# Later weight pieces, early gate and up columns, and reordered score products in a two-layer gated cross-attention kernel

**Trace summary.** One profiled execution on the slowest core, in us unless ns is written; L12 is line 12 of the kernel. 1 busy time (PEld: TensorE's weight loads), 2 busy tenths in 40 slices (PEclk: granted clock), 3 DMA queues, 4 the chain that ended last, 5 costly groups with the idle time before them and its releaser, 6 DMA issues. The chain is left out here.

```text
span 1650.6 us, 26125 instructions
## 1 busy us (share of the span) xinstructions
PE 1535.9 (93%) x9128; PEld 1394.1 (84%) x9128; DVE 1142.7 (69%) x2766; ACT 817.8 (50%) x1701; POOL 415.4 (25%) x552
## 2 busy tenths in 40 slices
PE   6978899999999999999999999999879879789798
PEld 5978889989988998988998998898757669767598
DVE  5467468758767866897888888877558969536612
ACT  3332764663573484476467357438546521346411
POOL 3242204202211220320320210456017500347000
PEclk9999899999999999999999999999989999999999
DMA  7757123223223313412322321222184339133343
GB/s 233 210 152 206 43 60 112 72 60 92 63 62 91 93 43 80 123 37 57 110 76 47 85 76 43 52 82 81 46 283 141 136 119 352 46 118 99 153 176 103
DMA packets 139086, 177.97 MB, mean 108 GB/s; under 512 B 54386, under 2 KB 104818, under 8 KB 137442
## 3 DMA queue, kind: packets, MB, share of 16 engines
q1 hardware_dynamic: 138802, 176.22, 35.3%
q10 hardware_dynamic: 144, 0.00, 0.0%
HBM read 134.12 MB, written 44.06 MB: 108 GB/s over the span
## 5 line engine op out<-in xcount | busy, mean ns | idle before, releaser
L170 POOL TENSOR_TENSOR keep_c_lo<-keep_home,keep_c_hi 128x256 fp32r<-128x256 f32 x192 | 137.4, 746 | 745.1 <-ACT keep_c_hi L982 490.6
L1186 DVE TENSOR_TENSOR a_p_lo<-a_ps,a_p_hi 128x400 fp32r<-128x400 f32 x384 | 219.0, 571 | 129.2 <-ACT a_p_hi L996 125.9
L1070 DVE TENSOR_REDUCE keep_home<-a_ps 100x2 f32<-100x512 f32 x392 | 254.0, 679 | 32.9 <-PE a_ps L1314 28.5
L992 ACT ACTIVATE a_ps<-a_ps 128x400 f32<-128x400 f32 (+1 forms) x416 | 204.1, 491 | 63.4 <-PE a_ps L33 63.4
L996 ACT ACTIVATE a_p_hi<-a_ps 128x400 fp32r<-128x400 f32 (+1 forms) x416 | 209.7, 504 | 42.3 <-PE a_ps L1383 5.4
L946 ACT ACTIVATE a_k_hi<-a_ps 96x256 fp32r<-96x256 f32 (+1 forms) x288 | 109.0, 378 | 171.7 <-PE a_ps L33 168.2
L1600 POOL TENSOR_TENSOR t_c_lo<-keep_home,t_c_hi 128x256 fp32r<-128x256 f32 (+1 forms) x168 | 113.3, 712 | 248.9 <-ACT t_c_hi L1593 167.8
L1314 PE MATMUL a_ps<-a_k_hi,keep_q_ring_hi 96*100 96x256 f32 (+1 forms) x896 | 168.1, 276 | 6.8 <-ACT a_k_hi L946 2.8
L31 PE MATMUL a_ps<-keep_c_hi,keep_wkv 128*128 128x256 f32 x576 | 168.8, 293 | 5.1 <-PEq L349 5.1
L1060 DVE TENSOR_TENSOR a_k_lo<-a_ps,a_k_hi 96x256 fp32r<-96x256 f32 (+1 forms) x288 | 121.3, 421 | 73.8 <-ACT a_k_hi L946 67.3
L31 PE MATMUL a_ps<-keep_q_ring_hi,a_k_hi 97*128 97x400 f32 (+1 forms) x416 | 152.4, 366 | 17.5 <-DMA keep_q_ring_hi<-a_tmax 10.6
(11 more groups left out here) (297 smaller groups left out, 3564.9 us busy)
## 6 DMA issues: line engine op xcount, KB each, us to landing
keep_home<-in_ctxT SPq DMA_DIRECT2D x40, 512.0 KB, 4.5
keep_home<-in_ctxT SPq DMA_DIRECT2D x16, 1024.0 KB, 6.6
t_c_hi<-f_hi_scratch SPq DMA_DIRECT2D x20, 768.0 KB, 5.7
t_c_lo<-f_lo_scratch SPq DMA_DIRECT2D x20, 768.0 KB, 7.3
f_hi_scratch<-keep_home SPq DMA_DIRECT2D x30, 256.0 KB, 2.9
f_lo_scratch<-keep_home SPq DMA_DIRECT2D x30, 256.0 KB, 4.1
keep_home<-in_ctxT SPq DMA_DIRECT2D x8, 840.0 KB, 7.1
keep_home<-recip_scratch SPq DMA_DIRECT2D x32, 150.0 KB, 2.7
```

The costliest lines, as they stand in the source:

```text
L170: last = nc.gpsimd.tensor_tensor(keep["c_lo"][:, slot, k, 0:n], keep["raw"][:, k, 0:n], keep["c_hi"][:, slot, k, 0:n].bitcast(F32), ALU.su ...
L992: nc.scalar.activation(bank, bank, ACT.Exp, scale=scale).then_inc(exp_done, 1)
L1070: nc.vector.tensor_reduce(maxima[:, heads[0]:heads[-1] + 1, at], ps[0:T, S0 + n % 3, 0:len(heads) * keys].rearrange("p (h k) -> p h k", h= ...
L1186: nc.vector.tensor_tensor(low[rows, s % RING, :], ps[rows, S0 + s % S_BANKS, 0:G * T], p_hi[rows, s % RING, :].bitcast(F32), ALU.subtract) ...
```

**Old kernel.**

| | before |
|---|---|
| median of 3 runs | 1653.83 us (1648.68 to 1662.54) |
| the profiled execution's own time | 1652.45 us |
| its span | 1650.6 us |
| mean granted clock of TensorE | 0.976 |
| PE busy | 1535.9 us (93%) |
| DVE busy | 1142.7 us (69%) |
| ACT busy | 817.8 us (50%) |
| POOL busy | 415.4 us (25%) |
| DMA | 177.97 MB, mean 108 GB/s |

**Task.**

```python
x = x + tanh(g_xattn[0]) * L0_xattn(layernorm(x), ctx)   # 16 heads, 4 key/value heads, head size 96
x = x + tanh(g_ffn[0])   * L0_ffn(layernorm(x))          # 4 streams, 50 Sinkhorn steps, one 128x128 product
x = x + tanh(g_xattn[1]) * L1_xattn(layernorm(x), ctx)   # one head over raw features
x = x + tanh(g_ffn[1])   * L1_ffn(layernorm(x))          # SwiGLU, 512 -> 1376 -> 512

def L1_xattn(text, features):        # "the features' attention"
    Q = text @ Wq.T + bq;  K = features @ Wk.T + bk
    return softmax(Q @ K.T / sqrt(512)) @ features

def L1_ffn(x):
    up = x @ W_up.T
    gate = silu(x @ W_gate.T)
    return (gate * up) @ W_down.T
```

**Change tried.**

- `W_SKIP`: each weight piece is loaded, split and stored three places later in the schedule of five places a batch.
- The waits for the stores of the last rows and of the weight pieces move from the end of the first attention's block to the start of SyncE's work in the next block.
- The twelve score products of a bank of features are ordered by part (high by high, high features by low queries, low features by high queries) and no longer by k; each part waits only for what it reads.
- In the first half's attention, ScalarE's table load is left out and it rounds the features' first bank before the first exponential; VectorE splits the features at other places between the Sinkhorn steps, and `SIDE_START` steps are gone.
- At the end of each half's attention, the transpose of the third batch's rows comes ahead of the last three weighted sums, and gate and up of the first two hidden chunks are computed there for the first three batches (columns 0 to 299); the feed-forward block computes only columns 300 to 399 of these two chunks.

```diff
-W_PER_BATCH = 5
+W_PER_BATCH, W_SKIP = 5, 3
@@ attend_context, SyncE
+        keep["rows_stored"], keep["weights_stored"] = stored, f_stored
...
                 def weights_at(b, i):
-                    if W_PER_BATCH * b + i <= 3 * NFC:
-                        next_weights(W_PER_BATCH * b + i)
+                    if 0 <= W_PER_BATCH * b + i - W_SKIP <= 3 * NFC:
+                        next_weights(W_PER_BATCH * b + i - W_SKIP)
...
                 store(B - 1, yn_ready, yn[:, :, :].rearrange("p n c -> p (n c)"), io["yn_4"])
-                sp.wait_ge(stored, 48 * B + 64)
-                sp.wait_ge(f_stored, 32 * 3 * NFC)
@@ attend_context, GpSimd
                 def split_weights(b, i):
-                    n = W_PER_BATCH * b + i
-                    if n < 3 * NFC:
+                    n = W_PER_BATCH * b + i - W_SKIP
+                    if 0 <= n < 3 * NFC:
@@ Late
-SCORE_PRODUCTS = [(k, part) for k in range(NK) for part in range(3)]
+SCORE_PRODUCTS = [(k, part) for part in (0, 2, 1) for k in range(NK)]
...
         for i in products:
             k, part = SCORE_PRODUCTS[i]
+            if i == NK and c == 0:
+                pe.wait_ge(self.qs_ready, b + 1)
+            if i == 2 * NK:
+                pe.wait_ge(self.c_ready, NSB * b + (c + 1))
             if i == 0:
-                pe.wait_ge(self.c_ready, NSB * b + (c + 1))
+                pe.wait_ge(self.c_hi_ready, NSB * b + (c + 1))
                 if c == 0:
-                    pe.wait_ge(self.qs_ready, b + 1)
+                    pe.wait_ge(self.qs_hi_ready, b + 1)
...
+    def gate_or_up(self, pe, i, j, cols):
+        n = FC[i % NFC][1]
+        hi, lo = (self.inner(self.weights(c, i)) for c in self.flat_c)
+        for k in range(NK):
+            mm = split_product(pe, self.ps[0:n, self.G0 + 2 * (i % 2) + j, cols], hi[:, j, k, 0:n], lo[:, j, k, 0:n],
+                               self.xnT[0][:, k, cols], self.xnT[1][:, k, cols], k == 0, k == NK - 1)
+        return mm
+
+    def early_gate_or_up(self, pe, half, f, j):
+        i = NFC * half + f
+        pe.wait_ge(self.raw_in[f % W_RING], self.raw_count(i))
+        pe.wait_ge(self.xnT_ready, self.turn_count(HB * half + HB - 2) + 1)
+        if half:
+            pe.wait_ge(self.h_lo_ready, i - 1)
+        self.gate_or_up(pe, i, j, EARLY_COLS)
+
     def gate_up(self, pe, half, f):
...
         for j in range(2):
-            for k in range(NK):
-                mm = split_product(pe, ps[0:n, self.G0 + 2 * (i % 2) + j, 0:HALF], hi[:, j, k, 0:n], lo[:, j, k, 0:n],
-                                   self.xnT[0][:, k, :], self.xnT[1][:, k, :], k == 0, k == NK - 1)
+            mm = self.gate_or_up(pe, i, j, LATE_COLS if f < 2 else slice(0, HALF))
         mm.then_inc(self.gu_done, 1)
...
+EARLY_COLS, LATE_COLS = slice(0, HALF - T), slice(HALF - T, HALF)
@@ attend_half, SyncE
             if half == 0:
+                sp.wait_ge(keep["rows_stored"], 48 * B + 64)
+                sp.wait_ge(keep["weights_stored"], 32 * 3 * NFC)
@@ attend_half, ScalarE
-            nc.scalar.preload_act_table_set("natural_log_exp_and_others")
-            if half == 0:
+            if half:
+                nc.scalar.preload_act_table_set("natural_log_exp_and_others")
+            else:
                 t.take_queries(act, first)
+                t.round_features(act, first, 0)
                 t.sk.exponentials(nc, act, SK_EXP)
-                t.round_features(act, first, 0)
+                t.round_features(act, first, 1)
                 t.sk.exponentials(nc, act, SK_LN)
-                t.round_features(act, first, 1)
+                t.round_features(act, first, 2)
                 t.sk.exponentials(nc, act, SK_EXP2)
-                t.round_features(act, first, 2)
@@ attend_half, VectorE
                 t.split_queries(dve, first)
+                t.split_features(dve, nc.vector, first, 0)
                 t.sk.softmax_rows(nc, dve, SK_SUMS)
-                t.split_features(dve, nc.vector, first, 0)
+                t.split_features(dve, nc.vector, first, 1)
                 t.sk.softmax_rows(nc, dve, SK_COLS)
-                for c in range(1, NSB):
-                    t.beside(dve, SIDE_START)
-                    t.split_features(dve, nc.vector, first, c)
+                t.split_features(dve, nc.vector, first, 2)
@@ attend_half, TensorE
             for b in batches:
                 t.tensor_features(pe, b)
+            pe.wait_ge(t.pT_ready, NSB * last + NSB)
+            t.tensor_norm_turn(pe, last - 1, t.P_BANK)
             for s in range(NF - WEIGH_LAG, NF):
                 t.weigh(pe, last, s)
-            pe.wait_ge(t.pT_ready, NSB * last + NSB)
-            t.tensor_norm_turn(pe, last - 1, t.P_BANK)
+            t.early_gate_or_up(pe, half, 0, 0)
+            t.early_gate_or_up(pe, half, 0, 1)
+            t.early_gate_or_up(pe, half, 1, 0)
             t.tensor_norm_turn(pe, last, t.P_BANK + 1)
+            t.early_gate_or_up(pe, half, 1, 1)
```

More of the change, by code:

```diff
@@ L1493 @@
 CHUNK_IN, CHUNK_ALL = 2 * NK * 128, 2 * NK * 128 + D
-SIDE_START = 3
 SIDE_EARLY, SIDE_MORE, SIDE_FEED = 3, (1, 7, 8, 11), 18
@@ L2020, in add_half @@
                                                 op0=ALU.mult, op1=ALU.add).then_inc(self.out_ready, 1)
+    def gate_or_up(self, pe, i, j, cols):
[12 more added lines that the diff above has]
+        self.gate_or_up(pe, i, j, EARLY_COLS)
     def gate_up(self, pe, half, f):
-        i, n, ps = NFC * half + f, FC[f][1], self.ps
+        i = NFC * half + f
         pe.wait_ge(self.raw_in[f % W_RING], self.raw_count(i))
@@ L2026, in gate_up @@
             pe.wait_ge(self.h_lo_ready, i - 1)
-        hi, lo = (self.inner(self.weights(c, i)) for c in self.flat_c)
         for j in range(2):
-            for k in range(NK):
-                mm = split_product(pe, ps[0:n, self.G0 + 2 * (i % 2) + j, 0:HALF], hi[:, j, k, 0:n], lo[:, j, k, 0:n],
-                                   self.xnT[0][:, k, :], self.xnT[1][:, k, :], k == 0, k == NK - 1)
+            mm = self.gate_or_up(pe, i, j, LATE_COLS if f < 2 else slice(0, HALF))
         mm.then_inc(self.gu_done, 1)
```

**After the run.**

| | before | changed |
|---|---|---|
| median | 1653.83 us (1648.68 to 1662.54, 9 runs) | 1636.55 us (1631.97 to 1641.41, 9 runs) |
| span of the profiled execution | 1650.6 us | 1634.8 us |
| mean granted clock of TensorE | 0.976 | 0.985 |

The account below looks back on a forecast made before the run. The prediction took TensorE, 93% busy, to bound the kernel, with idle time in a few places. Gains of 8 + 5 + 9 = 22 us took 1653.8 to 1632 us, range 1619 to 1645; faster by over 1% had 0.70.

Parts of the forecast that it names:

- First batch: TensorE's 10.59 us stop before its first products, waiting for the row of maxima; 8 us gain counted, bounds 4 and 12.
- The caution that the maxima might stand behind the large copies anyway: First batch: maxima may still wait behind large copies already queued, so only 8 of the 10.6 us were counted.
- Last batch: The three weight pieces dropped from the first batch reappear in the last one; a loss below 1 us was expected.
- The way to slower: Weight pieces hold the last batch's queue some 15 us and first-batch maxima still land late; end near 1664 us.
- Opening of the features' attention: First scores no longer wait for the low part, earlier opening, no 1.28 us table load; VectorE becomes limit; 5 us gain.
- leaving the landing of the stores to the next block: Start of the features' attention: not waiting for stores in the old block brings the opening about 1.5 us forward.
- End of each half's attention: Early 300-column gate and up products fill TensorE's idle time, late 100-column ones cost about 5.3 us; 4.5 us gain a half.
- The sum, 8 + 5 + 9: Gains of first batch, features' opening and both halves' attention ends added to 22 us, from 1653.8 to 1632 us.

**Why the prediction was nearly right, and where it was wrong.**

The prediction said 1632 us, 22 us less; measured were 1636.55 us and 17.3 us less (16.7 by the ratio, between 12.9 and 20.7). The main cause of the gain is idle time of TensorE that went in two places. In the first batch the transfer queue no longer waits for a weight store behind large copies before it places the row of maxima: TensorE's wait fell from 10.6 to 1.2 us, and with the weight pieces put back at their old places it was 9.2 us and the kernel took 1643.96 us, 7.4 us more. At the end of each half's attention, early gate and up products fill a wait of 5.1 us; with gate and up put back whole, the kernel took 1642.85 us, 6.3 us more. Why it is not 22 is shown only in part: the gain counted for the opening of the features' attention was too large and the loss in the last batch too small, while the first batch, by the traces, gave more than was counted. That the total came within 5 us of the forecast is in part luck, since these errors cancel.

- **First batch, 8 us expected (4 to 12).** The reason was right: the queue waited for a store to land before it issued the row of maxima. From the start of the block to the second batch's first scores the time fell from 218.4 to 207.5 us, 10.9 us, and with the pieces back it was 218.1 us. The caution that the maxima might stand behind the large copies anyway took 2.6 us off the 10.6 and was not needed: the wait left was 1.15 us. With one piece left there to be stored, the queue was silent for 15.4 us, about as long as with three (14.2 us), two of which had landed before the copies, and TensorE waited 6.0 us. On this the Trainium skill, DMA: Bandwidth & Descriptors, section "Queues, rings and completion order", says that the increment that reports a transfer lands only after every earlier write of the same DMA engine. The trace agrees, as the store behind the copies kept the queue for those 15.4 us. The Trainium skill says on the same page, section "Anatomy of one DMA — SWDGE (gpsimd) path", that a wait on a semaphore is served by the sequencer that issues; here the queue issues nothing in those 15.4 us.
- **Last batch, loss below 1 us expected.** This term was too small. In the changed kernel GpSimd's split of a piece, 0.63 and 1.29 us, put the next context chunk off by 2.8 us, and TensorE waited 2.1 us for it, which it did not before. Over five traces with the pieces moved later the time from the seventh batch's first scores to the eighth's is 2 us longer than over three with the old places. One of the five splits no piece in the last batch and is longer all the same, so the split is not all of it. The way to slower that the prediction named, some 15 us lost in the last batch and an end near 1664 us, did not come. Nor does 1664 follow from its own terms: without the 8 us of the first batch and with 15 us lost, the other gains of 5 and 9 us leave 1655.
- **Opening of the features' attention, 5 us expected.** As far as the runs tell, this is the term that was sized worst. The scores began sooner as said: their wait is 3.21 us, where two traces of the kernel before have 10.28 and 8.79. But with the old opening put back, the kernel took 1637.10 us, no measurable difference, and its trace lost 4.3 us at the first scores and only 2 to 3 us from one batch later on. The prediction named VectorE as the next limit there and still counted 5 us. Of these it gave 1.5 us to leaving the landing of the stores to the next block; no gain of that is seen, as ScalarE's idle time around the change of block is 2.95 us with the landing waited for and 3.03 us without.
- **End of each half's attention, 4.5 us a half.** The mechanism was right. The 48 late products take 5.4 us where 5.3 was estimated, and the wait of 5.1 us was filled. In the second half, putting gate and up back whole costs 5.4 us against the changed kernel's trace and 4.4 against the mean of five. In the first half it costs 2.9 and 3.4.
- **The sum, 8 + 5 + 9.** It adds gains of TensorE as if nothing else limited it. In one stretch something else does: from the end of the first attention to the last down products of the first half. TensorE waits there at the end for a chain that starts on VectorE. With 36 small VectorE operations of side work left out, that wait fell from 4.5 to 0.2 us and the stretch from 196.0 to 191.0 us, though TensorE's work was the same. But this limit does not account for the shortfall. The stretch fell from a mean of 203.4 us (two traces) to 195.4 us (three), 8.0 us of the 9.5 that the opening and the first half's early columns were to give. Nor did the change lengthen the wait: it was 3.2 us before, and 1.4, 4.5 and 4.5 us in three kernels that are the same in this stretch.
- A loss of about 4 us between that feed-forward and the second half's scores looks in the two first traces like part of the change and is not. A second trace of the kernel before shows 39.0 us there where the first had 35.5 and the changed kernel has 39.8. The granted clock in the same ten microseconds of the same kernel was 0.83 and 0.56. On this the Trainium skill, TensorE: Matmul & The Clock Gate, section "What's actually happening", says that one kernel shows different numbers of slow matmuls at its start from run to run; here the like is seen in mid-kernel.

The parts undone one at a time cost 7.4, 6.3 and 0.6 us, 14.3 together, against 17.3 us for all; by the ratios it is 5.6, 6.4 and 0.3 us, 12.3 together, against 16.7. The difference is within the intervals, which are 4 to 5 us wide to each side. What the rest of the shortfall against 22 us is, stays open.

**What to carry to other kernels.**

A transfer queue that waits for its own store holds all that is issued behind it; look for a gap in the queue's issues, and keep such a store out of the place just after large transfers and just before a small urgent one. Before you add up idle time removed from one engine in several places, look for another engine whose work runs through them, and test it by taking some of that work away. A wait or a loss of a few us seen in one pair of traces is worth a second trace of the old kernel, and a look at a variant that is the same in that stretch, before it is explained.

**What was not expected of the hardware.**

- The landing of the two 256 KB stores of one weight piece, issued behind the output weights and the copies of two weight matrices held the queue 14.2 us in the kernel before, 14.5 with the pieces put back and 15.4 with them two places later, where the page before gives a median of 2.9 and 4.1 us from issue to landing for these stores.
- The clock after one and the same wait of 3.3 us stood at a mean of 0.83 in one execution and 0.56 in another over ten microseconds. From the last high down product to the second half's first scores the one took 35.5 us and the other 39.0.
- Products of 100 columns follow each other every 0.11 us at the high clock, those of 300 every 0.14 us and those of 400 every 0.18 us: a fourth of the columns costs more than half the time.
